# A prologue of its own for batch 0 in a Mamba-plus-experts kernel

## The diff under test

Batch 0 gets a function of its own on ScalarE, VectorE and TensorE in place of iteration(-1). The input projection writes its four chunks to the four banks of psX, and taps, convolution and Silu go chunk by chunk. The projections and the sums of softplus use psY, psF and psB. Softplus runs in two halves of two chunks, its loss term on VectorE. The constants are loaded in another order and counted in three groups; the statistics of batch 0 no longer stand behind the setup. What follows, iteration(0) onwards, is as it was.

```diff
-        NCONST = 18
+        NCONST = 11
...
+            for s, dst, src in (
+                (consts_in, nw, norm_w),
+                (consts_in, nb_, norm_b),
+                (consts_in, win, winT.rearrange("(k p) n -> p k n", p=P)),
+                (consts_in, cw, conv_w.rearrange("(c p) k -> p c k", p=P)),
+                (consts_dt, xp, xprojT.rearrange("(c p) r -> p c r", p=P)),
+                (consts_dt, dtw, dt_w),
+                (consts_dt, dtb, dt_b),
+                (consts, alog, A_log.rearrange("(c p) d -> p c d", p=P)),
+                (consts, dcol, D),
+                (consts, gw, gate_w.rearrange("(k p) e -> p k e", p=P)),
             ):
-                sp.dma_start(dst[:], src).then_inc(consts, 16)
+                sp.dma_start(dst[:], src).then_inc(s, 16)
...
-            loss(0, 0)
...
-            act.wait_ge(consts, 16 * NCONST)
-            nc.scalar.activation(alog[:], alog[:], ACT.Exp).then_inc(aexp, 1)
-            act.wait_ge(setup, 1)
...
-            for q in range(Q):
-                lead(0, 0, q)
-            iteration(-1, 1, True, True, False, False)
+            def first_front():
+                A, B = slice(0, CH), slice(CH, C)
+
+                def tap(c):
+                    act.wait_ge(inproj_ready, c + 1)
+                    nc.scalar.activation(acc[:, c], psX[:, c], ACT.Identity,
+                                         scale=cw[:, c, TAPS - 1:TAPS]).then_inc(tap_done, 1)
+
+                def silu(c):
+                    act.wait_ge(conv_done, c + 1)
+                    nc.scalar.activation(xh[0][:, c], acc[:, c], ACT.Silu).then_inc(
+                        xh_ready if c == C - 1 else xh_chunk, 1)
+
+                def z(h):
+                    for c in range(CH * h, CH * (h + 1)):
+                        last = nc.scalar.activation(acc[:, c], psY[:, 0], ACT.Identity,
+                                                    scale=dtw[:, c:c + 1], bias=dtb[:, c:c + 1])
+                    last.then_inc(z_done if h else z_half, 1)
+
+                def absolute(h, part):
+                    act.wait_ge(z_done if h else z_half, 1)
+                    nc.scalar.activation(tmp[:, part], acc[:, part], ACT.Abs).then_inc(sf if h else abs_half, 1)
+
+                def exponential(h, part):
+                    act.wait_ge(sf if h else abs_half, 1)
+                    nc.scalar.activation(tmp[:, part], tmp[:, part], ACT.Exp,
+                                         scale=-1.0).then_inc(u_ready if h else u_half, 1)
+
+                def one_plus_u(h, part):
+                    act.wait_ge(u_ready if h else u_half, 1)
+                    nc.scalar.activation(lt[:, part], tmp[:, part], ACT.Identity,
+                                         bias=1.0).then_inc(sf if h else w_half, 1)
+                    act.wait_ge(sf if h else w_half, 2 if h else 1)
+                    nc.scalar.activation(lt[:, part], lt[:, part], ACT.Identity,
+                                         bias=mone[:]).then_inc(lt_ready if h else lt_half, 1)
+
+                def logarithm(h, part):
+                    act.wait_ge(lt_ready if h else lt_half, 1)
+                    nc.scalar.activation(dt[0][:, part], lt[:, part], ACT.Ln,
+                                         bias=1.0).then_inc(soft_ready if h else soft_half, 1)
+
+                def relu(h, part):
+                    nc.scalar.activation(acc[:, part], acc[:, part], ACT.Relu).then_inc(
+                        relu_ready if h else relu_half, 1)
+
+                def square(h, part):
+                    act.wait_ge(loss_ready if h else loss_half, 1)
+                    nc.scalar.activation(dt[0][:, part], tmp[:, part], ACT.Square,
+                                         scale=HALF_ROOT).then_inc(sq_ready if h else sq_half, 1)
+
+                def keep_dt(c):
+                    act.wait_ge(dt_summed, c + 1)
+                    nc.scalar.activation(dt[0][:, c], (psY[:, 1], psF[:], psY[:, 0], psY[:, 1])[c],
+                                         ACT.Identity).then_inc(dt_ready, 1)
+
+                act.wait_ge(mv0_ready, 1)
+                moments(3, 0, mv0[0], 1.0 + EPS, eps2c)
+                apply(3, h1, xin, range(J)).then_inc(h1_ready, 1)
+                act.wait_ge(consts_in, 16 * 4)
+                for k in range(KC):
+                    act.wait_ge(h1T_ready, k + 1)
+                    nc.scalar.activation(hT[:, k], (psF, psB)[k][:], ACT.Identity,
+                                         scale=nw[:, k:k + 1], bias=nb_[:, k:k + 1]).then_inc(hT_ready, 1)
+                act.wait_ge(consts, 16 * NCONST)
+                nc.scalar.activation(alog[:], alog[:], ACT.Exp).then_inc(aexp, 1)
+                tap(0)
+                tap(1)
+                silu(0)
+                tap(2)
+                silu(1)
+                tap(3)
+                silu(2)
+                silu(3)
+                ln_exp_tables()
+                act.wait_ge(consts_dt, 16 * 3)
+                act.wait_ge(dtin_ready, 1)
+                z(0)
+                absolute(0, A)
+                exponential(0, A)
+                one_plus_u(0, A)
+                logarithm(0, A)
+                act.wait_ge(proj_ready, 1)
+                nc.scalar.activation(prow[0][:], psF[:], ACT.Identity).then_inc(prow_kept, 1)
+                relu(0, A)
+                square(0, A)
+                z(1)
+                absolute(1, B)
+                exponential(1, B)
+                one_plus_u(1, B)
+                logarithm(1, B)
+                keep_dt(0)
+                keep_dt(1)
+                relu(1, B)
+                square(1, B)
+                act.wait_ge(setup, 2)
+                decays(0, 0, 0)
+                decays(0, 0, 1)
+                act.wait_ge(mv0_ready, 2)
+                moments(3, 1, mv0[1], 1.0 + EPS, eps2c)
+                keep_dt(2)
+                keep_dt(3)
+                act.wait_ge(dt_ready, C)
+                apply(3, h1, xin, range(J)).then_inc(h1_ready, 1)
+
+            first_front()
...
-            for i in range(RD):
-                nc.vector.memset(decay[i][:, :, 0:1], 0.0)
-            dve.wait_ge(consts, 16 * NCONST)
-
-            for g in range(4):
-                nc.vector.tensor_copy(w_bc[:, :, g, :], xp[:, :, 1:1 + G3])
-            dve.wait_ge(ident_made, 2)
-            nc.vector.tensor_scalar(minus[:], ident[:], -1.0, None, ALU.mult)
-            for r in range(2):
-                half = slice(r * HP, (r + 1) * HP)
-                nc.vector.tensor_tensor(dD[half], ident[half, half].unsqueeze(1).broadcast_to([HP, C, HP]),
-                                        dcol[half].unsqueeze(2).broadcast_to([HP, C, HP]), ALU.mult)
-            dve.wait_ge(aexp, 1)
-            nc.vector.tensor_scalar(aneg[:], alog[:], -1.0, None, ALU.mult).then_inc(setup, 1)
...
-            for q in range(Q):
-                lead(0, 0, q)
-            iteration(-1, 1, True, True, False, False)
+            def first_front():
+                lead(0, 0, 10)
+                dve.wait_ge(consts_dt, 16 * 3)
+                for g in range(4):
+                    last = nc.vector.tensor_copy(w_bc[:, :, g, :], xp[:, :, 1:1 + G3])
+                last.then_inc(setup, 1)
+                dve.wait_ge(ident_made, 2)
+                nc.vector.tensor_scalar(minus[:], ident[:], -1.0, None, ALU.mult)
+                dve.wait_ge(consts_in, 16 * 4)
+                for c in range(C):
+                    dve.wait_ge(tap_done, c + 1)
+                    for m in range(1, TAPS):
+                        last = nc.vector.scalar_tensor_tensor(
+                            out=acc[:, c, m:L], in0=psX[:, c, 0:L - m],
+                            scalar=cw[:, c, TAPS - 1 - m:TAPS - m], in1=acc[:, c, m:L],
+                            op0=ALU.mult, op1=ALU.add)
+                        if m == TAPS - 1:
+                            last.then_inc(conv_done, 1)
+                        else:
+                            cf.link(0, last)
+                dve.wait_ge(conv_done, C)
+                for i in range(RD):
+                    nc.vector.memset(decay[i][:, :, 0:1], 0.0)
+                dve.wait_ge(consts, 16 * NCONST)
+                for r in range(2):
+                    half = slice(r * HP, (r + 1) * HP)
+                    nc.vector.tensor_tensor(dD[half], ident[half, half].unsqueeze(1).broadcast_to([HP, C, HP]),
+                                            dcol[half].unsqueeze(2).broadcast_to([HP, C, HP]), ALU.mult)
+                dve.wait_ge(aexp, 1)
+                nc.vector.tensor_scalar(aneg[:], alog[:], -1.0, None, ALU.mult).then_inc(setup, 1)
+                lead(1, 1, 10)
+                for h in range(H):
+                    part = slice(CH * h, CH * (h + 1))
+                    dve.wait_ge(soft_ready if h else soft_half, 1)
+                    nc.vector.tensor_tensor(lt[:, part], lt[:, part], dt[0][:, part],
```

(68 more changed lines are left out.)

## The program it belongs to

```python
h = layernorm(layernorm(x)) * norm_w + norm_b
h = h @ in_proj_w.T                                   # 256 -> 512
h = silu(sum(hp[:, k:k + L, :] * conv_w[:, k] for k in range(4)))
proj = h @ x_proj_w.T                                 # dt_in, B (16), C (16)
dt = softplus(dt_in @ dt_proj_w.T + dt_proj_b)
A = -exp(A_log)
# for each t: state = exp(A * dt_t) * state + B_t * x_t ; y_t = state . C_t + D * x_t
out = silu(y) @ out_proj_w.T + shortcut
...
x = x + layernorm(out)
x = x + layernorm(shared_expert(xn) + routed_expert(xn))
```

## Baseline

| | |
|---|---|
| median of 3 runs | 1578.79 us (1577.54 to 1582.05) |
| the profiled execution's own time | 1582.94 us |
| its span | 1581.0 us |
| TensorE / VectorE / GpSimd / ScalarE busy | 76% / 66% / 65% / 51% |
| first scan starts | 105.43 us |
| setup instructions on VectorE start | 13.29 us |

### Profiler output for the unedited kernel

How to read it: one execution, slowest core, us unless ns; L and a number is a source line. 1 busy time by engine, 2 the same in 40 slices (tenths; PEclk the granted TensorE clock), 3 DMA queues, 4 the chain that set the end, 5 groups by cost and what they waited for, 6 DMA issues and landing times. The chain is left out here.

```text
span 1581.0 us, 15574 instructions
## 1 busy us (share of the span) xinstructions
PE 1205.1 (76%) x4766; PEld 530.7 (34%) x4767; DVE 1040.5 (66%) x1049; ACT 800.2 (51%) x1376; POOL 1026.3 (65%) x477
## 2 busy tenths in 40 slices
PE   2456587796886876986886886764999989999950
PEld 1121121331331322321322331323555556666630
DVE  2149899899899889899899899791311112323237
ACT  2445656776776865865866866444111111111127
POOL 0049999999999999999999999980361000000025
PEclk9889799999999989889989887876999999999985
DMA  2160130240140140122122122012952021111135
GB/s 56 55 249 1 55 134 0 69 159 2 69 150 10 56 148 27 56 97 76 46 88 82 38 95 83 1 54 93 374 188 68 2 76 40 46 40 46 40 102 180
DMA packets 77953, 128.46 MB, mean 81 GB/s; under 512 B 7616, under 2 KB 56384, under 8 KB 73792
## 3 DMA queue, kind: packets, MB, share of 16 engines
q1 hardware_dynamic: 67120, 108.93, 20.5%
q10 hardware_dynamic: 7696, 10.36, 1.9%
q0 software_dynamic: 3072, 8.39, 1.7%
HBM read 95.94 MB, written 31.72 MB: 81 GB/s over the span
## 5 line engine op out<-in xcount | busy, mean ns | idle before, releaser
L483 POOL TENSOR_TENSOR state<-state,cbc 128x1024 f32<-128x1024 f32 x256 | 611.8, 2410 | 14.4 <-DVE state L956 14.3
L956 DVE TENSOR_TENSOR_SCAN state<-psX,bx 128x1024 f32<-128x1024 f32 x256 | 577.8, 2278 | 57.8 <-ACT psX L694 32.3
L694 ACT ACTIVATE psX<-dt,aneg 128x511 f32<-128x511 f32 x512 | 330.8, 679 | 222.2 <-DVE state L956 220.7
L1233 PE MATMUL psY<-state,ident 64*64 64x512 f32 x2048 | 294.0, 667 | 47.9 <-POOL state L483 47.9
L472 POOL TENSOR_TENSOR bx<-xh,bbc 128x1024 f32<-128x1024 f32 x128 | 309.2, 2416 | 29.7 <-DVE state L956 29.7
L550 POOL DMA_INDIRECT fy<-slot_out,slot x32 | 33.0, 1031 | 341.7 <-DMA slot_out<-yo 332.3
L1225 PE MATMUL bank<-prow,ident 128*128 128x512 f32 x256 | 161.0, 714 | 114.5 <-DVE bx L944 114.4
L944 DVE TENSOR_TENSOR bx<-xh,bank 128x1024 f32<-128x1024 f32 x128 | 153.0, 1195 | 0.0
L1233 PEld LDWEIGHTS psY<-state,ident 64*64 64x64 f32 x2048 | 65.3, 142 | 240.3 <-issue 127.7
L1065 DVE TENSOR_TENSOR actN<-sg,psX 128x512 f32<-128x512 f32 x39 | 26.8, 688 | 142.1 <-ACT sg L791 142.1
L1225 PEld LDWEIGHTS bank<-prow,ident 128*128 128x128 f32 x256 | 46.4, 216 | 203.8 <-DVE bx L944 159.6
(11 more groups left out here) (145 smaller groups left out, 1578.8 us busy)
## 6 DMA issues: line engine op xcount, KB each, us to landing
cbc<-bc_rows SPq DMA_DIRECT2D x32, 1024.0 KB, 4.9
bbc<-bc_rows SPq DMA_DIRECT2D x16, 1024.0 KB, 6.0
slot_in<-ao SPq DMA_DIRECT2D x1, 4992.0 KB, 26.8
xsl<-slot_in SPq DMA_DIRECT2D x39, 128.0 KB, 2.2
slot_out<-yo ACTq DMA_DIRECT2D x39, 128.0 KB, 2.4
xin<-in_x SPq DMA_DIRECT2D x8, 512.0 KB, 4.2
xr<-in_x SPq DMA_DIRECT2D x8, 512.0 KB, 6.0
x_rows<-ao SPq DMA_DIRECT2D x8, 512.0 KB, 2.9
```

What stands on the lines that cost most here:

```text
L483: nc.gpsimd.tensor_tensor(w[:], w[:], cbc[:, n].unsqueeze(1).broadcast_to([P, CH, L]), ALU.mult).then_inc(weighted, 1)
L694: e = nc.scalar.activation(decay[q % RD][:, c, 1:L], dt[par][:, h * CH + c, 1:L], ACT.Exp, scale=aneg[:, h * CH + c, n:n + 1])
L956: nc.vector.tensor_tensor_scan(st[q % RS][:].rearrange("p c t -> p (c t)"), decay[q % RD].rearrange("p c t -> p (c t)"), bx[q % RB][:].rea ...
L1233: done = nc.tensor.matmul(psY[o * HP:(o + 1) * HP, r], weights(half, c), src[half, c], start=first, stop=last_)
```

## Measured

New time over old: 0.970, so faster.

The changed kernel takes 1530.86 us (median of 4 runs, 1528.64 to 1533.31) against 1579.01 us before (median of 4 runs): 48.1 us less, a ratio of 0.970 with a 95% interval of 0.968 to 0.972. Its profiled execution took 1531.43 us.

A forecast was written before the change was run, and what follows sets the result against it. The start was taken as a serial chain and later batches as paced by GpSimd and VectorE, unchanged. 46 us at the third scan plus 1 us for GpSimd's early products gave 1532 us, range 1523 to 1541.

The forecast's parts named there:

- the end followed one for one: Start before the first scan: nothing overlaps, later batches keep their pace, so time lost there comes off the end in full.
- The constants: Start of batch 0: statistics need only x, not the last constant, and start at about 6 us; 9 us saved.
- Four banks for the projection: Input projection of batch 0: projection paces a chunk at about 3.4 us against 6.9; three chunks save some 10 us.
- Silu and the dt projection by chunk: Batch 0 after the convolution: Silu and the dt projection follow chunk by chunk, saving about 7 us.
- The first z: Start of softplus in batch 0: the savings ahead of it put the first z near 34 us.
- The three terms: Savings ahead of the first z: statistics 9 us, projection some 10 us, Silu and dt projection about 7 us.
- Softplus and the first scans: First z to first scan: halves at equal ScalarE time, loss pass on VectorE, sums partly hidden; first scan near 54 us.
- Not the whole of the first scan's gain: Third scan: its decays wait for the last two keeps and batch 1's normalisation, near 65 against 111.1 us; 46 us taken.
- One more us because GpSimd has its first products made ahead: First scans: GpSimd has its first products made ahead, 1 us more gained.
- The way to a slower kernel: Zero fill and broadcast loads collide with first scans, GpSimd starves, TensorE's clock falls later: 1585 us; chance of slower 0.01.

## Review

### Why the prediction was right, and where its terms were off

**The main cause: a serial start became shorter, and the end followed one for one.** Up to the first scans of batch 0 almost nothing on the chain of work overlapped, so that every us taken out of it brought the steady batches forward. The fourth scan moved from 114.48 to 66.01 us, by 48.5 us, and the medians differ by 48.1 us, where 47 us was forecast (1532 us against 1530.86 us, inside 1523 to 1541 us). Of the 48.5 us, 31.7 us lie ahead of the first instruction of softplus, the first z (60.93 to 29.23 us), and 16.8 us between it and the fourth scan. The steady batches kept their pace: from the 11th scan to the last it is 919.38 us before and 917.99 us after. Undoing single parts of the change shows what the gain is made of: the input projection put back behind the convolution of the chunk ahead cost 15.8 us, the constants in one group ahead of the statistics 10.4 us, softplus in whole passes with its loss term on GpSimd 8.2 us, one Silu with the dt projection behind it 6.2 us. All four together cost 36.6 us, and the kernel that keeps only the rest of the change is 10.5 us faster than before; of that rest, the sums spread over three banks with the first decays ahead of the last keeps cost 6.1 us when they alone were undone.

**The constants, put at 9 us: right, 10.6 us measured.** The forecast was that the statistics of batch 0 need only x and start at about 6 us. They moved from 14.94 to 4.36 us, 10.6 us, as x had landed earlier. Waiting for all constants again brought back 9.0 us of it; the other 1.6 us are setup instructions that no longer stand ahead.

**Four banks for the projection, put at some 10 us: mis-sized, 14.0 us measured.** From the first matmul of the projection to the end of the last convolution it took 27.60 us before (24.62 to 52.22) and 13.62 us after (12.88 to 26.50). With the projection alone made serial again the first z came 13.3 us later and the end 15.8 us. The forecast let the projection pace a chunk at 3.4 us, the slow pace that its matmuls had before. But with four banks TensorE runs on without a break and doubles its pace; the convolution paces the chunk at 2.26 us (9.03 us for four). The weight loads of the changed kernel show the step (start us, us):

```profile
15.57 0.34 PEld L1277 LDWEIGHTS psX<-lt,win 128*128 128x128 f32 x1 [0.52 <-issue]
16.43 0.34 PEld L1277 LDWEIGHTS psX<-lt,win 128*128 128x128 f32 x1 [0.52 <-issue]
17.24 0.19 PEld L1277 LDWEIGHTS psX<-lt,win 128*128 128x128 f32 x1 [0.48 <-issue]
17.67 0.19 PEld L1277 LDWEIGHTS psX<-lt,win 128*128 128x128 f32 x1 [0.24 <-issue]
```

They start 0.86 us apart and then 0.43 us apart. TensorE had been busy since 9.98 us by then, but for 0.96 us between the transposes and the projection. The factor of 2 is that of the clock's two levels, 1.2 and 2.4 GHz. With the projection made serial again, TensorE idles 3.13 us between chunks and all four chunks take the slow 3.75 to 3.78 us. The granted clock of these stretches reads 1.00 at either pace, so the step is seen in the spacing alone, and that it is the clock's is inferred from the factor of 2. The Trainium skill, "TensorE: Matmul & The Clock Gate", section "What's actually happening", says that the default state is throttled and activity releases it; by that rule a broken-up projection pays twice, once for the waits and once for slow matmuls, and the trace agrees. It isn't so in every run: with all four parts undone, two of the four chunks took 3.25 and 2.81 us after the same 3.1 to 3.2 us of idling.

**Silu and the dt projection by chunk, put at 7 us: 6.0 us measured.** The first z came 8.71 us after the last convolution before and 2.73 us after it in the changed kernel; with one Silu again the end came 6.2 us later.

**The first z, forecast near 34 us, came at 29.23 us.** The three terms add up to 26 us, which from 60.93 us gives 35 and not 34 us; the move was 31.7 us. The banks gave 4.0 us more than their term, the constants 1.6 us more, Silu and the dt projection 1.0 us less, and the stretch from the statistics to the projection, for which there was no term, became 1.2 us shorter (9.68 to 8.52 us), with its two transposes done in one go to two banks.

**Softplus and the first scans: right in kind, a little too hopeful.** From the first z to the first scan the forecast had 20 us (34 to 54), and it took 22.2 us. It said that softplus in halves costs the same ScalarE time. But a pass over half the chunks takes 1.06 us against 1.91 us for the whole; the eight operations from z to the square took ScalarE 17.8 us in halves and 16.2 us before, 1.6 us more. And ScalarE idled 1.75 us ahead of the second keep (its copy of a finished sum out of the bank, at 47.69 us), waiting for TensorE's second sum; the matmuls of the first had run at the slow pace (weight loads 0.85 us apart). VectorE's second loss pass was slow too, 2.57 us against 1.23 us for the first, but it ended at 48.05 us and ScalarE needed it only at 49.13 us, so it cost nothing here. That the total came out only 1.1 us off, with the first z 5 us early, is in part luck: too small a gain up to z, too large a one behind it and 1 us that did not come offset each other.

**Not the whole of the first scan's gain: right.** The forecast took 46 us from the third scan, not 51 us from the first. The first scan came 54.0 us earlier, but the third only 48.5 us (62.57 against 111.07 us), as it waits for the last keep at 58.58 us and then for 2.07 us of normalisation of batch 1. It was forecast near 65 us, 2.4 us too late.

**One more us because GpSimd has its first products made ahead: wrong.** The lead shrank from 48.5 us at the fourth scan to 47.9 us at the 11th. GpSimd had its first two products made ahead in the kernel before too, by 87.60 us, and its third product waited for a scan in both (20.19 us before, 3.57 us after). After the fourth scan VectorE goes to the convolution of batch 1 and waits 0.45 us for its tap, and the fifth scan follows 4.97 us later against 4.42 us before.

**The way to a slower kernel did not happen.** The strongest case against a gain was that the zero fill and the broadcast loads, issued earlier, collide with the first scans, GpSimd starves, and TensorE's clock falls later in the batches. The 5 MB zero fill was issued at 41.36 us in place of 74.46 us and ran beside the first scans, but VectorE and GpSimd were busy 27.66 and 25.34 of 28.50 us from the fourth scan to the 11th (27.55 and 26.62 of 27.94 us before), and the granted clock of the batches was 0.90 against 0.89.

**What stays open.** The four parts undone together cost 4.0 us less than in sum. At the first z 1.7 us are missing, and TensorE's quicker chunks and dt projection in that kernel are worth 2.3 us there. Another 2.2 us go missing between the first z and the fourth scan: the kernels that undid constants, projection or Silu alone took 1.2, 0.8 and 0.3 us longer over this stretch than the changed kernel, and the kernel with all four undone only 0.2 us longer than the one with softplus whole. Why was not isolated. Some 4 us of the 10.5 us that remain beyond the sums (the setup beside the chain, the two transposes in one go) were not tried alone.

### What to carry to other kernels

Ahead of a pipelined loop, code that was cut for overlap runs alone: there, one bank that many pieces share is a chain. Here a first iteration of its own, over all banks, by chunks and halves, and with its constants in the order of need, shortened the start by 48 us. Measure such a change at the scan where the steady pace begins, not at the first one: here the first scan promised 54 us and the fourth 48.5 us, and the end gave 48.1 us. When a chain of short matmul bursts becomes one run, its matmuls themselves may get faster (here their weight loads started 0.86 us and then 0.43 us apart), and the pace is then set by the next engine; estimate with both paces.

### What the runs showed of the hardware beyond that

- VectorE and GpSimd take turns when both of VectorE's inputs lie in SBUF. In the changed kernel GpSimd's first product ran from 44.62 to 46.97 us (2.35 us, as alone). VectorE's subtraction started at 45.48 us and ended at 48.05 us, 1.08 us after that product; alone it takes 1.23 us in all. GpSimd's second product then took 3.33 us, ending 2.2 us after the subtraction:

```profile
L484 POOL TENSOR_TENSOR bx<-xh,bbc x1: 3334/3334/3334, 46.9 to 46.9; 128x1024 f32<-128x1024 f32 x1
```

  So neither ran slowly beside the other; each was held until the other's instruction in flight had ended. In the kernels with constants, projection, Silu or sums undone alone the subtraction also ended 1.1 us after the product. With softplus whole, the 4.62 us of the two min passes are 1.34 and 3.36 us, and each ended 1.1 us after a product (durations in ns, least, median, largest):

```profile
L1101 DVE SCALAR_TENSOR_TENSOR lt<-lt,dt x2: 1340/2350/3361, 49.0 to 50.2; 128x1024 f32<-128x1024 f32 x2
```

  The DMA traffic isn't the cause: the min pass at 50.27 us of the changed kernel, with the zero fill still running and GpSimd idle, took 1.23 us. The scans, with psX in PSUM and only bx in SBUF, keep 2.26 to 2.29 us throughout. The Trainium skill, "GPSIMD Engine Reference", section "1. Specifications", says that GpSimd shares its SBUF interfaces with VectorE, with contention when a VectorE instruction has two SBUF inputs; this agrees.
- The loss term over four chunks takes 4.49 us on GpSimd. On VectorE half of it takes 1.23 us when GpSimd is idle, so 2.46 us for both halves; in the changed kernel the second half was held up and took 2.57 us. The Trainium skill, "GPSIMD Engine Reference", section "3.1 Elementwise — side-by-side cycle accounting", gives 4497 ns on GpSimd and 2293 ns on VectorE for a two-input fp32 add of 2048 elements; the trace agrees, with two starts in place of one on VectorE.
- The same matmuls can run at either pace, and an edit elsewhere can change which. The first projection chunk of batch 1, whose code no edit touched, took 1.98 to 1.99 us in the kernel before, in the changed one and with constants or Silu undone, but 3.62 to 3.78 us with the projection serial, with softplus whole, with all four undone and with the sums one by one. There the fifth scan followed the fourth 0.6 to 1.2 us later than in the changed kernel; that part of what these kernels cost lies in a later stage than the edit.
